# Modulation tiles beside the weight rounding, the second norm eight steps earlier, the last quantization two stages a place

## The edit

The 24 modulation tiles leave the background list and get no place in it: while a "tern" piece heads the list, one is loaded and multiplied at the steps 0, 4, 9 and 13 of a group. The mean of the up weights is summed and scaled directly after its tiles. The second norm of group 0 begins once the last query projection has been made, not when the projection queue is empty, with two empty stages fewer, and the projections of group 29 of the steps are run out without being spread. New background pieces get their starts up to step 456, not 470. In down(6) the side work takes two quantization stages a slot.

```diff
--- before.py
+++ after.py
@@ -91,7 +91,7 @@
                 if st["cur"] is None:
                     if not queue:
                         return
-                    if budget < 1e6 and st["now"] - min(ends[:2]) < BANK_GAP:
+                    if budget < 1e6 and st["now"] - (ends[1] if st["one"] else min(ends[:2])) < BANK_GAP:
                         return
                     b = 1 if st["one"] or ends[1] < ends[0] else 0
                     st["cur"], st["at"] = self.job(*queue.popleft(), b), 0
@@ -113,9 +113,8 @@
         bg = deque()
         for m in range(2):
             bg.extend(("mean", m, k) for k in range(32))
-        bg.append(("sum", 0, 0))
-        bg.extend(("mod", 0, k) for k in range(24, 48))
-        bg.append(("sum", 1, 0))
+            bg.append(("sum", m, 0))
+        mods = deque(range(24, 48))
         for m in range(2):
             bg.extend(("tern", m, k) for k in range(32))
         bg.extend(("mean", 2, k) for k in range(32))
@@ -165,10 +164,17 @@
                     self.piece[(kind, m, k)] = (b, self.stg_uses[b])
                 if kind != "sum":
                     self.loads[slot].append((kind, m, k))
-                ps = {"mean": ["mean"], "tern": ["p1", "p2"], "mod": ["mod"],
-                      "sum": ["sum", "scale"] if m != 1 else ["sum", "vb", "scale"]}[kind]
+                ps = {"mean": ["mean"], "tern": ["p1", "p2"],
+                      "sum": ["sum", "scale"]}[kind]
                 for i, p in enumerate(ps):
                     later.append((step + bgs["ahead"] + 3 * i, (p, m, k), i == len(ps) - 1))
+
+            if start and mods and bg[0][0] == "tern" and step % 16 in (0, 4, 9, 13):
+                k = mods.popleft()
+                self.loads[slot].append(("mod", 0, k))
+                later.append((step + bgs["ahead"], ("mod", 0, k), False))
+                if k == 47:
+                    later.append((step + bgs["ahead"], ("vb", 0, 0), False))
 
         def queue_group(c, q):
             todo = [(c, 0, q + 1)] if q < 3 else []
@@ -213,7 +219,7 @@
         def norm2(g, wide):
             w = []
             if wide:
-                a = ([["load"]] + [w] * (9 if g == 0 else 5) +
+                a = ([["load"]] + [w] * (7 if g == 0 else 5) +
                      [["cast0"], ["cast1"], w, ["stat0", "cast2"], ["stat1", "cast3"], w, ["stat2"],
                       ["stat3"], w, ["var"], ["root"], ["recip"]] +
                      [["times%d" % j, "minus%d" % j] for j in range(4)] +
@@ -256,7 +262,7 @@
                 if a % 16 == 15:
                     rest.append(("divide", a // 16))
             if s < LAST:
-                run(slot, st["due"] / max(1, 11 - kt))
+                run(slot, st["due"] / (1 if s // 16 == 29 else max(1, 11 - kt)))
             if rest:
                 what, g = rest.popleft()
                 self.rest[slot].append((what, g))
@@ -265,14 +271,14 @@
                 else:
                     x2.add(g)
                 rest_end[0] = s
-            if s >= 29 * 16 and 28 in x2 and not queue and st["cur"] is None:
+            if s >= 29 * 16 and 28 in x2 and ("qk", 7, 0, 3) in self.jid and st["cur"] is None:
                 if not began:
                     began = True
                     st["one"] = True
                     norm2(0, True)
                 if side:
                     ln_stages(slot)
-            tick(slot, s, 9 if s % 16 in ((0, 2, 4, 7, 9, 11, 13) if s < 470 else ()) else None)
+            tick(slot, s, 9 if s % 16 in ((0, 2, 4, 7, 9, 11, 13) if s < 456 else ()) else None)
             step += 1
         while rest:
             what, g = rest.popleft()
@@ -318,8 +324,9 @@
             for i in range(16):
                 if side:
                     ln_stages(("C", g - 1, i))
-                if qside:
-                    qn_stage(("C", g - 1, i))
+                for _ in range(2 if g == 7 else 1):
+                    if qside:
+                        qn_stage(("C", g - 1, i))
             if g < 7:
                 while g + 1 not in ready:
                     ln_stages(("pre", g + 1))
```

## The computation

```python
mod = (silu(c) @ wmod).reshape(B, 6, 1, -1)          # sa, ca, ga, sb, cb, gb
ga, gb = sign(ga) * max(|ga|, 0.25), sign(gb) * max(|gb|, 0.25)
h = layernorm(x) * (1 + ca) + sa
x = x + ga * attention(h, W_qkv)                     # softmax over 2048 keys, 16 heads
h = layernorm(x) * (1 + cb) + sb
gate, up = silu(bitlinear(h, w_gate)), bitlinear(h, w_up)     # 1024 -> 4096
x = x + gb * bitlinear(gate * up, w_down)                     # 4096 -> 1024
# bitlinear: rows quantized to 127 levels of their largest magnitude, weights to
#            -1, 0, 1 times the mean magnitude of the whole matrix
```

## The kernel as it stood

| what | value |
|---|---|
| time, median of 3 (lowest to highest) | 1574.59 us (1569.53 to 1727.27) |
| profiled execution, its time and its slowest core's span | 1573.53 us, 1571.8 us |
| TensorE matmuls busy | 1398.9 us (89%) |
| VectorE busy | 1111.8 us (71%) |
| ScalarE busy | 1022.5 us (65%) |
| GpSimd busy | 379.9 us (24%) |
| GpSimd's first operation of the weight rounding (L1421), 96 times | starts from 410.8 to 958.6 us |
| matmuls recorded in 960 to 1000 us, and in 1000 to 1040 us | 252, 364 |

### Its profile

How to read it: one execution, slowest core, us unless ns; L and a number is a source line. 1 busy time by engine, 2 the same in 40 slices (tenths; PEclk the granted TensorE clock), 3 DMA queues, 4 the chain that set the end, 5 groups by cost and what they waited for, 6 DMA issues and landing times.

```text
span 1571.8 us, 29369 instructions; the slowest of 8 cores (1556.5 to 1571.8 us)
## 1 busy us (share of the span) xinstructions
PE 1398.9 (89%) x9702; PEld 955.1 (61%) x9702; DVE 1111.8 (71%) x1794; ACT 1022.5 (65%) x1322; POOL 379.9 (24%) x341
## 2 busy tenths in 40 slices
PE   0489899999999999999757996999999999999997
PEld 0354344434453354433346785888898888988886
DVE  5667787788766656678767776768686777777561
ACT  2348777787778877888925578756657474755451
POOL 7210000001256765541214452101010000101011
PEclk9689999999999999999979997999999999999998
DMA  8926655655254644456534544506042230405043
GB/s 275 294 65 198 201 162 183 212 208 204 97 165 155 174 161 148 148 163 221 186 111 128 169 144 149 168 2 188 2 121 69 65 125 27 163 2 162 2 146 110
DMA packets 88371, 222.82 MB, mean 142 GB/s; under 512 B 8480, under 2 KB 37408, under 8 KB 88224
## 3 DMA queue, kind: packets, MB, share of 16 engines
q1 hardware_dynamic: 86208, 214.60, 42.7%
q0 software_dynamic: 1728, 6.29, 2.3%
q10 hardware_dynamic: 288, 0.07, 0.0%
HBM read 206.24 MB, written 20.97 MB: 145 GB/s over the span
## 4 chain that ended last, share of the span: by engine, by line
PE 67%; DVE 13%; issue 6%; ACT 4%; DMA 4%; SPq 3%; POOL 3%; DVEq 0%; POOLq 0%; ACTq 0%
PE psS L710 13%; PE psS L719 13%; PE psV L740 12%; PE psV L636 10%; PE psS L620 9%; PE psP L583 3%; PE psP L599 3%; DVE Dt L1065 1%; DVE Dt L1071 1%; SPq L1496 1%; POOL stg L1421 1%; DMA stg<-wg 1%; SPq L1501 1%; DMA xin<-x 1%; ACT PT L929 1%
## 5 line engine op out<-in xcount | busy, mean ns | idle before, releaser
L929 ACT ACTIVATE PT<-psS 128x1024 bf16<-128x1024 f32 x512 | 508.1, 1027 | 145.5 <-PE psS L620 139.3
L620 PE MATMUL psS<-Qz,Kz 128*128 128x512 bf16 x1024 | 309.5, 385 | 28.6 <-ACT PT L929 21.3
L636 PE MATMUL psV<-PT,Vt 128*128 128x512 bf16 x1024 | 286.6, 382 | 16.4 <-DVE Rt L1075 16.2
L719 PE MATMUL psS<-hq,tu 128*128 128x256 bf16 x2048 | 249.0, 276 | 19.7 <-DVE gup L1268 19.7
L710 PE MATMUL psS<-hq,tg 128*128 128x256 bf16 x2048 | 248.5, 275 | 9.2 <-DVE hq L1169 9.2
L740 PE MATMUL psV<-gq,dt 128*128 128x256 bf16 x2048 | 235.2, 276 | 17.3 <-DMA dt<-td 12.4
L719 PEld LDWEIGHTS psS<-hq,tu 128*128 128x128 fp8e4 x2048 | 201.8, 99 | 46.7 <-issue 21.8
L740 PEld LDWEIGHTS psV<-gq,dt 128*128 128x128 fp8e4 x2048 | 202.5, 99 | 44.7 <-issue 19.4
L710 PEld LDWEIGHTS psS<-hq,tg 128*128 128x128 fp8e4 x2048 | 202.5, 99 | 35.2 <-issue 9.9
L620 PEld LDWEIGHTS psS<-Qz,Kz 128*128 128x128 bf16 x1024 | 92.3, 98 | 167.4 <-issue 96.8
L636 PEld LDWEIGHTS psV<-PT,Vt 128*128 128x128 bf16 x1024 | 99.4, 98 | 143.2 <-issue 28.8
(11 more groups left out here) (143 smaller groups left out, 1570.7 us busy)
## 6 DMA issues: line engine op xcount, KB each, us to landing
stg<-wg SPq DMA_DIRECT2D x64, 512.0 KB, 5.7
stg<-wu SPq DMA_DIRECT2D x64, 512.0 KB, 4.9
stg<-wd SPq DMA_DIRECT2D x64, 512.0 KB, 4.7
dt<-td SPq DMA_DIRECT2D x64, 512.0 KB, 4.6
wm<-wmodT SPq DMA_DIRECT2D x48, 512.0 KB, 9.2
xin<-x SPq DMA_DIRECT2D x16, 512.0 KB, 16.3
xr<-xT SPq DMA_DIRECT2D x32, 256.0 KB, 3.4
x2d<-xr SPq DMA_DIRECT2D x32, 256.0 KB, 2.0
```

Of the source, the lines that this page charges most:

```text
L620: ins = te.matmul(bankS(2 * b + hd), Kz[c % 2][hd][:, kt * 128:(kt + 1) * 128], Qz[g % 3][hd], start=True, stop=True)
L636: ins = te.matmul((psA, psD)[hd], Vt[c % 3][:, vo:vo + 128], PT[a % NPT][:, hd * 512:(hd + 1) * 512], start=(kt == 0), stop=(kt == 15))
L719: ins = te.matmul(bankS(2 + b)[:, o_ * 256:(o_ + 1) * 256], tu[:, w:w + 128], hq[g % 2][:, db * 256:(db + 1) * 256], start=(db == 0), stop ...
L929: se.activation(PT[s % NPT], psS[:, (s % 2) * 1024:(s % 2 + 1) * 1024], AF.Exp, scale=0.125).then_inc(act_exp, 1)
```

## A guess before measuring

TensorE was taken to bound the kernel almost everywhere, except for waits between attention and feed-forward and near the end. The terms 12 + 4 + 7 + 3 = 26 us gave 1548 us, range 1534 to 1565 us.

## Timing with the edit

New time over old: 1.0101, so slower.

The kernel became slower by 1.0%: the ratio to the kernel before is 1.0101 (95% interval 1.0086 to 1.0117), with medians of 1590.69 us after and 1572.3 us before.

The account below looks back on a forecast made before the run.

Parts of the forecast that it names:

- The wait on `dt` should go: 12 us: At the first down product: TensorE's 12.4 us wait for the rounded down weights read back disappears, winning 12 us.
- half of it is done there: Inside attention: about half of the down-weight rounding is done there, as background work moves forward by over three 16-step groups.
- Eight steps earlier is about 11 us ... I count 7 us: Between attention and first gate matmul: earlier norm gains about 11 us, more than the 8.79 us `hq` wait; 7 us counted.
- a delay of the norm by GpSimd: Before the first gate matmul: GpSimd now rounds while it centres the norm, one reason for counting only 7 us.
- no longer take places: In the background list: the 24 modulation tiles leave, so everything behind them moves forward by over three groups of 16 steps.
- ScalarE is freed ... 4 of the 19.7 us: Beside the gate and up products: ScalarE, freed of rounding, saves 4 of the 19.7 us TensorE waits for `gup`.
- I count 3 us: Before the last down product: two quantization stages a place remove 6 us lost, but TensorE meets the maximum's transpose sooner; 3 us.
- The way to be slower: Inside attention: modulation multiplies and earlier norm delay TensorE 3 us in each of the last 16 groups, 1610 us; slower 0.03.
- the three outcomes: Whole kernel's time: faster by over 2% 0.34, within 2% 0.63, slower 0.03.

## Looking back

### Why the prediction was wrong

The forecast was a gain of 26 us; the kernel became 1.0% slower, some 16 us. The main cause of the slowdown: the last 63 of the 512 attention steps took 114.4 instead of 90.9 us, because the change put two things into queues in which attention's own work stands. Rounding of the down weights moved into them: 12.1 us by itself, with the norm left where it was. The second norm moved up: 10.3 us by itself, in the kernel before. With the rounding kept out of these steps, and all else as in the change, they took 95.8 us, and the ratio to the kernel before fell from 1.0101 to 1.0024. A second loss, 11.0 us, lies at steps 160 to 320. The step of the prediction that failed is that it put both losses at nothing: its sum has no term for what the moved work costs attention.

- "The wait on `dt` should go: 12 us": the first down product would no longer wait for the rounded down weights, read back as `dt`. The wait went, the 12 us did not: from the end of gate_up(1), the gate and up products of the second group of tokens, to down(1), the second down product, the time fell from 102.8 to 100.2 us. ScalarE and VectorE were still quantizing the first group's product meanwhile, and the down product now waited 7.7 us for that (its other operand, `gq`). The term was mis-sized, 2.6 us instead of 12: two operands were late together, and the profile names the one that came last. The other way round it is the same: with the rounding kept out of attention the wait on `dt` came back, 7.2 us, and the stretch grew by 1.1 us.
- The rounding moved into attention was taken for free. The forecast was that half of it is done there; 18 of 32 tiles were. The step that failed is that this costs attention nothing. GpSimd rounds in program order ahead of the rows that the next scores need (4.1 us of TensorE's wait). And beside the rounding VectorE took 20.3 us for its part of the norm's maximum, 12.0 us before and 14.1 us with the rounding kept out, so that TensorE waited 12.6 us for the maximum; it had waited 7.7 us before, and 1.7 us with the rounding kept out.
- "Eight steps earlier is about 11 us ... I count 7 us": the norm moved up, so that the first gate product no longer waits for it. The gate did come 9.7 us sooner after attention, and 2.7 us were given back in gate_up(0): 7.0 us. The number came out, in part by luck, for the reason given did not hold: the norm was not late at the gate, whose wait fell from 9.2 to 0.4 us, and why gate_up(0) became longer was not looked into. The forecast saw a delay of the norm by GpSimd, but no cost of the norm to attention: its first cast came before its load had landed, and the exponentials stood behind it in ScalarE's queue: ScalarE stood for 6.58 us, TensorE for 7.23 us. With five more steps between load and cast, in the kernel before with the norm moved up, steps 474 to 477 fell from 12.5 to 4.2 us, as before the change, and the last 63 steps from 101.2 to 95.4 us.
- The modulation's tiles, said to "no longer take places", were taken for free too. Without places of theirs, 46 instead of 28 weight tiles are rounded beside the 24 multiplies, and steps 160 to 320 took 11.0 us more: TensorE waited 12.2 instead of 4.3 us for the division, which VectorE makes. Multiplying the modulation's tiles six steps later, so that none waited for its load, changed nothing (223.9 against 223.4 us). That the added work on VectorE is the cause is argued from its busy time, 171.0 instead of 150.8 us, and not shown by a run.
- "ScalarE is freed ... 4 of the 19.7 us", of the waits for the product of gate and up: gate_up(1) took 4.1 us less. ScalarE had written 17 of the 32 rounded down tiles from gate_up(1) on, and now writes none there; in gate_up(0) it writes 14 instead of 15, and that stage gained nothing. "I count 3 us" at the end, for two quantization stages a place: 4.8 us. Both hold; the last quantization's term was a little too small.
- The way to be slower was named, the modulation's multiplies and the earlier norm that "hold up TensorE inside attention", with 1610 us and a chance of 3% for a slowdown by over 2%. The place was right. Of the holders the earlier norm was named, though it held up TensorE through ScalarE; the rounding of the down weights was not. Its 1610 us do not follow from its own terms: 3 us in each of 16 groups are 48 us, which make 1596 us with the forecast's 1548 us and 1623 us with the time before. A loss named as a way to be wrong should have been a term of the sum.
- That the time stayed within 2%, the likeliest of the three outcomes in the forecast (0.63), is luck: losses of a size that the sum did not have were partly offset by gains, 34.5 against 19.4 us.

The sum as measured: 7.0 + 2.6 + 4.1 + 4.8 = 18.5 us won (forecast 26), and 11.0 + 23.5 us lost, less 0.9 us won at steps 320 to 448. That is 15 us, and the ratio's 1.0% is 16 us.

### What to carry to other kernels

Work moved "into the shadow" of a stage goes into the queues of engines that the stage itself uses: look for what stands behind it there, engine by engine, before taking it for free, even on an engine that is busy for a quarter of the time. The cast that waited 6.58 us for its load held up every exponential queued behind it, so the distance from load to first use is to be sized by the time a load takes in that stretch (8.35 us here), not by the count of steps. A stand of TensorE costs more than its own length when the clock is lower behind it: here two matmuls took 1.01 instead of 0.59 us. And a long wait with one releaser is only worth the distance to the next operand that is late.

### What the runs showed of the hardware

Some of VectorE's instructions became two to three times as long while GpSimd worked. VectorE's lines of the norm in the last 64 steps of the kernel before (busy us, mean ns of one, idle before):

```profile
L1117 DVE TENSOR_SCALAR x2n<-x2n,bvec,modv 128x256 f32<-128x256 f32 x8 | 3.6, 523 | 0.0
L1125 DVE SCALAR_TENSOR_TENSOR la<-x2n 128x512 f32<-128x512 f32 x3 | 2.0, 684 | 0.0
```

and of the kernel after:

```profile
L1251 DVE TENSOR_SCALAR tdo<-stg 128x1024 fp8e4<-128x1024 f32 x17 | 12.9, 773 | 21.8 <-DMA td<-tdo 17.5 <-POOL stg L1432 4.3
L1124 DVE TENSOR_SCALAR x2n<-x2n,bvec,modv 128x256 f32<-128x256 f32 x8 | 8.3, 1092 | 4.0 <-POOL x2n L1419 4.0
...
L1132 DVE SCALAR_TENSOR_TENSOR la<-x2n 128x512 f32<-128x512 f32 x3 | 3.6, 1237 | 0.0
```

The same instruction takes 1092 instead of 523 ns, and 1237 instead of 684 ns. These are means, and single instructions are clearer. Over all eight cores of the kernel after, the first of them took 397 to 408 ns each time that GpSimd stood, and 1121 to 1321 ns each time that it started behind an instruction of GpSimd still under way. The second took 678 to 684 ns with GpSimd standing and up to 1520 ns beside it. In the kernel before with the norm moved up alone, the first has 1138 ns too, beside GpSimd's own part of the norm, while the second stays at 682 ns: no rounding ran beside it there. Not every instruction is stretched: the sum of a tile's magnitudes (TENSOR_REDUCE, 128x1024) took 1214 ns on average with GpSimd standing and 1210 ns beside it, and the division's `Rt`, whose inputs include PSUM, 683 to 685 ns either way.

The first row of the kernel after shows another block in VectorE's queue: 17.5 us of waiting until a rounded tile's buffer had been stored.

The Trainium skill, "SBUF — State Buffer", section "Who interferes with whom", says that VectorE and GpSimd share a pair of ports, held as an exclusive lock, and that a VectorE instruction with two SBUF inputs contends with a GpSimd instruction that reads SBUF. The second pair of rows, an instruction that reads `x2n` twice, agrees with it: 684 ns without and 1237 ns with the rounding beside it.

The norm's load of 1 MB in the kernel after took from 757.93 us (issue) to 766.28 us (the cast that it released), 8.35 us.
